# Probability tiles transposed by DMA in three of four sequences, and one gate block moved between two halves of the last AV group

### Which function is being tuned?

```python
xn = _layernorm(x)                        # x: 32 x 2048 x 1024, float32
q, k, v = split(einsum('bnd,ed->bne', xn, w_qkv), 3)      # 512 wide each
sim = einsum('bid,bjd->bij', q, k) * 512 ** -0.5
attn = softmax(where(causal, sim, -max))
a = einsum('bnd,od->bno', einsum('bij,bjd->bid', attn, v), w_out) + b_out
gate = einsum('bsd,hd->bsh', xn, w_gate / 127)            # hidden 3072
up = einsum('bsd,hd->bsh', xn, w_up / 127)
f = einsum('bsh,dh->bsd', silu(gate) * up, w_down / 127)
out = x + a + f
```

### What was edited?

In the second to fourth sequence each tile's transposes leave TensorE, and the copies out of PSUM leave ScalarE and VectorE. In their place SyncE issues one transposing DMA for each tile, from `p_buf` straight to `kv[:, 16384:]`. The exponentials of tile n now wait for the DMA of tile n - 2, and the first AV unit of a group waits for the DMA of the group's last tile. In all four sequences the first gate block (16 matmuls) is issued ahead of AR instead of behind it. The first sequence keeps its transposes on TensorE.

```diff
@@ the banks of PSUM used by transposes
-        if _kind in ("T", "LT"):
+        if _s == 0 and _kind in ("T", "LT"):
@@ new helper
+        def probs_transposed(e, s, n):
+            if s == 0:
+                banks_done(e, p_bank(s, n) + TBANKS[n])
+            else:
+                e.wait_ge(s_pt[0], 16 * ((s - 1) * 8 + n // 2 + 1))
+                if n:
+                    e.wait_ge(s_pt[1], 16 * ((s - 1) * 8 + (n + 1) // 2))
@@ prog_tensor; the body of gate_up is that of the old loop, for w = 0 or 1
+            def gate_up(s, hf, hb, w):
...
+                mm.then_inc((s_gate, s_up)[w], 1)
...
-                    elif kind == "T":
+                    elif kind == "T" and s == 0:
...
+                        if kind == "AR" and n == 0:
+                            gate_up(s, 0, 0, 0)
...
-                                banks_done(e, p_bank(s, tiles - 1) + TBANKS[tiles - 1])
+                                probs_transposed(e, s, tiles - 1)
...
+                        if hf or hb:
+                            gate_up(s, hf, hb, 0)
+                        gate_up(s, hf, hb, 1)
@@ prog_scalar, ahead of the exponentials
-                            e.wait_ge(s_tr, p_bank(s, n - 2) + TBANKS[n - 2])
+                            if s == 0:
+                                e.wait_ge(s_tr, p_bank(s, n - 2) + TBANKS[n - 2])
+                            else:
+                                e.wait_ge(s_pt[n % 2], 16 * ((s - 1) * 8 + n // 2))
@@ prog_gpsimd, ahead of the broadcasts into p_buf and q_fm
-                    e.wait_ge(s_tr, p_bank(s - 1, NT - 1) + 2)
+                    e.wait_ge(s_exp, s * NT)
+                    if s == 1:
+                        e.wait_ge(s_tr, p_bank(0, NT - 1) + 2)
+                    else:
+                        probs_transposed(e, s - 1, NT - 1)
@@ prog_sync
+                for n in range(NT if s else 0):
+                    g = n // 4
+                    if g and n % 4 == 0:
+                        e.wait_ge(s_unit, s * NU + UNIT[s][(g - 1, "AV", 3)] + 1)
+                    e.wait_ge(s_p, s * NT + n + 1)
+                    e.dma_start_transpose(out=kv[:, 16384:].rearrange("p (j c) -> p j c", j=NT)
+                                          [:, 0: n + 1, (n % 4) * 128: (n % 4) * 128 + 128],
+                                          in_=p_buf[:, (n % 2) * T: (n % 2) * T + (n + 1) * 128]
+                                          ).then_inc(s_pt[n % 2], 16)
```

### Where does the old version spend its time?

How to read it: one execution, slowest core, us unless ns; L and a number is a source line. 1 busy time by engine, 2 the same in 40 slices (tenths; PEclk the granted TensorE clock), 3 DMA queues, 4 the chain that set the end, 5 groups by cost and what they waited for, 6 DMA issues and landing times.

```text
span 2799.5 us, 34222 instructions; the slowest of 8 cores (2791.9 to 2799.5 us)
## 1 busy us (share of the span) xinstructions
PE 2731.4 (98%) x13504; PEld 1286.7 (46%) x13504; DVE 777.6 (28%) x1067; ACT 444.4 (16%) x562; POOL 65.1 (2%) x119
## 2 busy tenths in 40 slices
PE   6899999999999999999999999999999999999998
PEld 2454444444445444444444544444444554444443
DVE  3542411223243331123234333122333421111110
ACT  3531110110033110011013211011102321101100
POOL 3000000000000000000000000000000000000000
PEclk8999999999999999999999999999999999999999
DMA  9997534334200453342510154434350013242322
GB/s 251 115 119 145 199 125 139 117 129 143 101 1 9 155 180 128 121 130 96 193 45 1 29 184 160 146 96 142 109 181 8 1 50 113 72 151 86 122 73 89
DMA packets 106139, 311.63 MB, mean 111 GB/s; under 512 B 11936, under 2 KB 12032, under 8 KB 104704
## 3 DMA queue, kind: packets, MB, share of 16 engines
q1 hardware_dynamic: 85680, 227.58, 25.6%
q0 software_dynamic: 14256, 59.82, 9.8%
q10 hardware_dynamic: 6048, 22.02, 2.4%
HBM read 295.70 MB, written 52.48 MB: 124 GB/s over the span
## 4 chain that ended last, share of the span: by engine, by line
PE 95%; issue 2%; DVE 1%; ACT 1%; DMA 0%; DVEq 0%; ACTq 0%; POOL 0%; SPq 0%; POOLq 0%
PE ps_s L447 32%; PE ps_s L474 18%; PE ps_u L447 16%; PE ps_u L474 6%; PE ps_u L419 4%; PE ps_s L361 4%; PE ps_u L406 4%; PE ps_u L414 4%; PE ps_u L410 3%; PE ps_s L466 3%; PE ps_t L376 1%; PE ps_u L466 1%; ACT kv L536 0%; PE ps_t L335 0%; DMA x_stage<-x_in 0%
## 5 line engine op out<-in xcount | busy, mean ns | idle before, releaser
L474 PE MATMUL ps_s<-kv,wd_buf 128*128 128x512 bf16 x2304 | 505.1, 379 | 0.0
L447 PE MATMUL ps_s<-xn_fm,wg_buf 128*128 128x512 bf16 x2048 | 462.9, 379 | 0.0
L447 PE MATMUL ps_s<-xn_fm,wu_buf 128*128 128x512 bf16 x2048 | 462.9, 379 | 0.0
L474 PEld LDWEIGHTS ps_s<-kv,wd_buf 128*128 128x128 bf16 x2304 | 225.4, 98 | 271.9
L447 PEld LDWEIGHTS ps_s<-xn_fm,wu_buf 128*128 128x128 bf16 x2048 | 200.4, 98 | 241.6
L447 PEld LDWEIGHTS ps_s<-xn_fm,wg_buf 128*128 128x128 bf16 x2048 | 200.2, 98 | 240.8
L564 ACT ACTIVATE sil_buf<-ps_s 128x1024 bf16<-128x1024 f32 x128 | 131.1, 1024 | 1099.0 <-PE ps_s L447 1098.9
L687 DVE SCALAR_TENSOR_TENSOR kv<-ps_s,sil_buf 128x1024 bf16<-128x1024 f32 x128 | 156.8, 1225 | 526.8 <-PE ps_s L447 526.3
L447 PE MATMUL ps_u<-xn_fm,wg_buf 128*128 128x512 bf16 x1024 | 231.5, 379 | 0.0
L447 PE MATMUL ps_u<-xn_fm,wu_buf 128*128 128x512 bf16 x1024 | 231.5, 379 | 0.0
L710 DVE SCALAR_TENSOR_TENSOR res<-ps_s,bias,res 128x1024 f32<-128x1024 f32 x48 | 61.6, 1284 | 471.4 <-PE ps_s L474 471.4
(11 more groups left out here) (84 smaller groups left out, 1410.9 us busy)
## 6 DMA issues: line engine op xcount, KB each, us to landing
wg_buf<-scr_g SPq DMA_DIRECT2D x192, 256.0 KB, 3.0
wu_buf<-scr_u SPq DMA_DIRECT2D x192, 256.0 KB, 3.3
wd_buf<-scr_d SPq DMA_DIRECT2D x64, 768.0 KB, 4.5
res<-x_t SPq DMA_DIRECT2D x64, 512.0 KB, 4.1
out<-res POOLq DMA_DIRECT2D x64, 512.0 KB, 3.7
x_stage<-x_in SPq DMA_DIRECT2D x50, 512.0 KB, 4.5
x_stage<-x_t ACTq DMA_DIRECT2D x42, 512.0 KB, 4.2
scr_g<-w_gate POOLq DMA_DIRECT2D x6, 1024.0 KB, 71.4
```

What stands on the lines that cost most here:

```text
L447: mm = e.matmul(pair(j, th * 512, 512), buf[:, (hb % 4) * 1024 + dc * 128: (hb % 4) * 1024 + dc * 128 + 128], xn_fm[:, dc * T + t0: dc * T ...
L474: mm = e.matmul(pair(ob % 3, th * 512, 512), wd_buf[:, (n % 3) * H + hc * 128: (n % 3) * H + hc * 128 + 128], h_ap(hc, th * 512, 512), sta ...
```

### How long did it take before?

| what | before |
|---|---|
| time, median of 3 | 2801.49 us (2800.81 to 2807.09) |
| profiled execution | 2801.03 us |
| its span, slowest core | 2799.5 us (all cores 2791.9 to 2799.5) |
| TensorE busy | 2731.4 us (98%) |
| VectorE busy | 777.6 us (28%) |
| ScalarE busy | 444.4 us (16%) |
| TensorE in the chain that ended last | 95% |
| span 1423 to 1565 us (attention of the third sequence): TensorE busy | 139.77 of 142 us |
| the same stretch: granted clock, DMA share | 1.00, 0.01 |

### What was expected?

TensorE was taken to bound the attention stretches. About 30 us saved (23 us of block transposes, the rest waits) less 6 us for DMA landings took 2801.5 us to about 2777 us, range 2767 to 2840.

### What happened to the run time?

Change in run time: -0.85%.

| what | before | after |
|---|---|---|
| time, median | 2801.49 us | 2777.02 us |
| ratio to before | | 0.9915, 95% interval 0.9903 to 0.9926 |
| profiled execution | 2801.03 us | 2779.01 us |
| its span, slowest core | 2799.5 us | 2777.5 us |
| TensorE busy | 2731.4 us | 2703.7 us |

The change made the kernel 24.5 us faster (0.85%).

What follows compares the result with a forecast made beforehand.

Steps and rivals of the forecast that it cites:

- TensorE bounds the attention stretches, the DMA engines stand idle: Attention stretches where the change acts: TensorE is busy nearly all the time and the DMA engines stand idle.
- 408 blocks at 0.056 us are 23 us: TensorE, three sequences of 136 blocks: removing 408 block transposes at 0.056 us for each further block saves 23 us.
- Three of the 4.2 us of idle time ahead of the transposes go: TensorE just ahead of the transposes: of 4.2 us idle over four sequences, about 3 us goes.
- AR's wait of 0.9 us for a copy out of PSUM goes, about 3 us: Start of AR: its 0.9 us wait a sequence for a copy out of PSUM goes, about 3 us more.
- Fewer copies save 1 to 2 us of waits for evictions: ScalarE and VectorE lose their copies, which may save another 1 to 2 us of waits for the units' evictions.
- Every TensorE slot that goes is a gain, as long as no new wait takes its place: Attention stretches: each slot taken off TensorE saves time unless a new wait replaces it; about 30 us saved in sum.
- A transposing DMA lands like a plain load of its size: Landing of each transposing DMA: 3.0 us for 256 KB, 4.1 us for 512 KB, perhaps 1 to 2 us more.
- The case in which the kernel ends slower, at 1.2 us a block: Slow transposing DMA: tile 15 lands 19 us after scaling, time about 2850 us; slower by over 0.3% had chance 0.30.
- 1 to 2 us of wait in each sequence at tile 11 and as much at tile 3, 6 us in all: AV at tile 11: 4.2 us of cover against some 5, so 1 to 2 us wait; similar at tile 3.
- The gate block covers tile 15's landing: Ahead of AR: with the gate block's 3.6 us added, 7 us of cover or more, enough for tile 15's DMA.
- The prediction's start of AR, 1575.3: AR would start about 1575.3: gate block's 3.6 us added, transposes' 2 us off, plus the wait; tile 15 scaled at 1567.7.
- 7 us of waits saved and 6 us of new ones: Waits saved: about 3 us ahead of transposes, 3 at AR, 1 to 2 for evictions; DMA landings give back 3 to 8.

### Why was the prediction right, and which steps of it missed?

The time was predicted at 2777 us and measured at 2777.0. **The main cause is TensorE's time on the 408 block transposes of three sequences.** Its busy time in the three attention stretches fell by 22.6 us, and they became 22.8 us shorter. With those transposes put back on TensorE beside the DMAs, unread, the kernel took 2791.7 us, 15 of the 24.5 us. The gate block moved alone, with no DMA transposes, gave about 4 us (ratio 0.9987, 95% interval 0.9973 to 1.0000). With the copies out of PSUM put back alone, a single run took 2783.0 us. Below, AL and AR are the left and right half of the last AV group, and numbers of single waits are of core 6.

- *TensorE bounds the attention stretches, the DMA engines stand idle.* Right. The DMA share rose there from 0.01 to 0.18 or 0.19, and plain loads of 512 KB landed in 3.9 us after and in 4.1 before, the medians of the whole span.
- *408 blocks at 0.056 us are 23 us.* Right: 22.6 us of busy time. The Trainium skill's page "VectorE: DVE Perf Modes", section "The three transpose paths", has 390 ns for a 128x128 block on TensorE. In this trace one block takes 219 ns, and 16 in a row 1.06 us. The measurement decides: the price of blocks in a row is their spacing, and not the time of a single one.
- *Three of the 4.2 us of idle time ahead of the transposes go.* Wrong. That figure is of the whole span, and was spread evenly over four sequences. TensorE's waits in the second to fourth sequence have no such row at all: all 4.2 us lay in the first, which keeps its transposes (there the same wait was 11.6 us after).
- *AR's wait of 0.9 us for a copy out of PSUM goes, about 3 us.* Right: it is gone, and the gate block alone took 1.1 us off each of the three stretches. It went in the first sequence too, which the prediction did not count.
- *Fewer copies save 1 to 2 us of waits for evictions.* About 1 us in sum, but as the balance of two effects, and not a term that can be added. The wait for the cast of Q fell from 2.5 to 1.2 us over the three sequences, and those for the evictions of AV rose from 7.5 to 7.8. Put back alone, the copies cost 5.9 us in the stretches, 1.6 of it at a lower granted clock. But TensorE's transposes had been filling waits. The longest wait, of AL's second unit for ScalarE, shows both: 1.60 us with transposes and copies, 0.75 with transposes alone, 2.44 with copies alone, 1.53 with neither. Each moves it by 0.8 to 0.9 us, in opposite ways, so the change, which takes both away, left it where it was.
- *Every TensorE slot that goes is a gain, as long as no new wait takes its place.* One did, and the sum has no term for it. The transposes had also stood ahead of the last tile's scores. Without them TensorE waits there 0.7 us in each of three sequences, 2.2 us in sum, until the exponentials of the tile before are done; with the transposes put back it did not wait there.
- *A transposing DMA lands like a plain load of its size.* Right for most: 4.3 us for tile 15's 512 KB against 3.9 to 4.1 for plain ones. The Trainium skill's page "Advanced Engine Details and Errata", section "X-Bar Transpose (TRN2)", has transposing DMAs as fast as regular ones. These rows agree. The case in which the kernel ends slower, at 1.2 us a block, would have shown 19 us there.
- *1 to 2 us of wait in each sequence at tile 11 and as much at tile 3, 6 us in all.* Too much: in the third sequence tile 11 landed at 1528.1 us and its AV began at 1528.25, with no wait. Only the second sequence had one, 1.4 us, where that DMA took 5.1 us and not 3.7.
- *The gate block covers tile 15's landing.* Right, with less to spare than the 7 us named. The tile was scaled at 1556.98, landed at 1561.4, and AR began at 1562.60: 5.6 us of cover. The prediction's start of AR, 1575.3, takes only the transposes' 1.06 us off and not the 2 us that it names; by its rows the cover was 6.7 us. With the gate block back behind AR, AR waited 2.2 us in each of three sequences, and the kernel took 2785.5 us.

So the busy time was forecast well and the waits were not. Forecast were 7 us of waits saved and 6 us of new ones. Measured in the three stretches were 4.1 us saved (2.8 ahead of AR, 1.3 for the cast of Q) and 3.9 us new, of which 1.4 are for a DMA and 2.2 for the exponentials, which the prediction left out. The errors cancel, and the agreement to a microsecond is largely luck.

### What carries over to other kernels?

When work leaves the engine that is the bottleneck, count its busy time in the stretch as the gain, and look separately at each wait that follows it in program order. Work that used to fill a wait gives back only part of itself: put back here, the transposes' 21.9 us of busy time cost 15 us. Work of another engine that delayed the end of that wait moves it the other way. Idle time ahead of a line has to be read by stretch before any of it is claimed for a change that acts on some stretches only. Moving work to an idle queue replaces throughput by latency, here 3.4 us a tile in the median (2.3 to 5.6), and each place that reads the result needs that much other work in front of it. One block of 3.5 us, put there from later, was worth 8.5 us in the three stretches, 1.8 of them by the granted clock.

### What was not expected?

TensorE's granted clock fell for a few microseconds behind two short waits. In the second sequence of the kernel with transposing DMAs and the gate block behind AR, TensorE waited 1.53 us and then 2.17 us, 5 us apart. Windows of 3 us on core 6 (busy us of each engine, granted clock, DMA share, GB/s):

```profile
873.00:876.00 3.00, 2.01 (x20) 1.61 (x17) 1.24 (x4) 1.93 (x2) 0.00 (x0) 1.00 0.31 65
876.00:879.00 3.00, 2.46 (x24) 2.24 (x25) 0.92 (x2) 0.77 (x4) 0.00 (x0) 1.00 0.14 28
879.00:882.00 3.00, 0.83 (x9) 0.58 (x7) 0.42 (x1) 0.00 (x0) 0.00 (x0) 0.99 0.79 147
882.00:885.00 3.00, 3.00 (x17) 2.13 (x16) 0.00 (x0) 0.00 (x0) 0.00 (x0) 0.50 0.00 0
885.00:888.00 3.00, 3.00 (x29) 2.64 (x28) 0.42 (x1) 0.37 (x1) 0.00 (x0) 0.94 0.02 5
```

The granted clock fell to 0.50 (1.2 GHz) for about 3 us, and this sequence's stretch had 146.0 us of busy time where the other two had 144.2 with the same matmuls: 1.8 us on top of the wait itself. In the other two sequences of that run the same pair of waits was followed by a clock of 1.00, so this pair alone doesn't decide it, and what does stays open. With the copies put back, in one sequence of three, a wait of 2.44 us was followed by 28 matmuls in 4.70 us and not 3.11. In the changed kernel, where the longest of these waits is 1.5 us, none of the three stretches showed it.
